# Attention scores of two units issued together, with the start and the first turning rearranged

## The diff under test

Two units to a step, and a new order around it.

The loop takes two units a step: scores of both, their rounds, then pv of the two units before. The rounds in the loop are spread over three groups. The turning of the next group's maxima moves from key tile 6 to key tile 4, and its copy from ScalarE to VectorE. The first turning goes into S instead of M. The second batch's two rows of ones are written by ScalarE at the start. The filler at the start is shorter and placed otherwise; one w_lo moves from GpSimd to VectorE, and GpSimd's other one waits for the first hT_lo. Statistics, normalization and conversions get other places.

```diff
-PIECES_IN = {u: 1 for u in range(NKT, NKT + 2 * PIECES)} | {3 * NKT: 2, 3 * NKT + 1: 3, 3 * NKT + 2: 3}
+PIECES_IN = {u: 1 for u in range(NKT - 3, 2 * NKT + 5)} | {2 * NKT + 6: 1, 2 * NKT + 7: 1, 3 * NKT: 2, 3 * NKT + 1: 2, 3 * NKT + 2: 2}
...
-             ("K", 3, 1): 2, ("V", 3, 0): 6, ("P", 3, CB): 1, ("V", 3, 1): 6, ("P", 3, SB): 1}
+             ("K", 3, 1): 2, ("V", 3, 0): 6, ("P", 3, CB): 2, ("V", 3, 1): 6, ("P", 3, SB): 2}
...
-STATS_AT = (None, ("Q", 0, 0), ("V", 1, 0))
-NORM_AT = (("K", 0, 1), ("K", 1, 0), ("V", 1, 1))
+STATS_AT = (None, ("V", 0, 0), ("V", 1, 0))
+NORM_AT = (("Q", 0, 0), ("K", 1, 0), ("V", 1, 1))
...
-TURN_AT = NKT - 2
+TURN_AT = NKT // 2
...
-STEP_ROUNDS = (2, 2, 2, 2, 2, 2, 0, 0) + (2, 2, 0, 0, 0, 0, 0, 0)
+STEP_ROUNDS = (2, 0, 2, 0, 2, 0, 0, 0) + (2, 0, 2, 0, 0, 0, 0, 0) + (2, 0, 2, 0, 0, 0, 0, 0)
...
+    def turned_m(g):
+
+        return S[:, 0:2, :] if g == 0 else M
...
-            if n == TURNED:
-
-                pe.wait_ge(mrow_ready, 1)
-
...
-            pe.wait_ge(max_done, rounds)
-            wait(pe, mrow_ready, g)
+            if g == 0:
+                pe.wait_ge(hT_full_ready, NCH * KT)
+                pe.wait_ge(hT_hi_ready, NCH * KT)
+            else:
+                pe.wait_ge(max_done, rounds)
+                wait(pe, mrow_ready, g)
...
-        pe.wait_ge(x_loaded[0], 16)
-        keep_clock(14, M[:, 0, 0:P])
+        keep_clock(9, M[:, 0, 0:P])
...
-                if use == ("S", 0, CA):
+                if use in (("P", 0, CA), ("S", 0, CA)):
+                    keep_clock(2, M[:, 0, 0:P])
+                if use == ("P", 0, SA):
                     turn_x(0, range(2))
-                if use == ("P", 0, SA):
+                if use == ("S", 0, SA):
                     turn_x(0, range(2, KT))
-                if use == ("S", 0, SA):
-                    keep_clock(4, M[:, 0, 0:P])
+                    keep_clock(2, M[:, 0, 0:P])
...
-        for u in range(UNITS):
+        for u in range(0, UNITS, 2):
             g, kt = u // NKT, u % NKT
-            rounds = rounds_of(u)
-            if kt > 0 or g == 0:
-                scores(u)
-                for n in rounds[:1]:
-                    max_scores(n)
+            rounds = [*rounds_of(u), *rounds_of(u + 1)]
+            if kt == 0 and g > 0:
+
+                pv(u - 2)
+            scores(u)
+            scores(u + 1)
+            for n in rounds:
+                max_scores(n)
...
             if u >= 2:
-                pv(u - 2)
-            if kt == 0 and g > 0:
-
-                scores(u)
-                for n in rounds[:1]:
-                    max_scores(n)
-            for n in rounds[1:2]:
-                max_scores(n)
-            if u >= 4 and u % 2 == 0:
+                if kt > 0 or g == 0:
+                    pv(u - 2)
+                pv(u - 1)
+            if u >= 4 and not direct((u - 4) // 2):
                 den((u - 4) // 2)
-            for n in rounds[2:]:
-                max_scores(n)
+            if kt == 0 and g > 0 and direct(u // 2 - 1):
+                den(u // 2 - 1)
...
-                turn_m(g + 1, rounds.start)
+                turn_m(g + 1, rounds_of(u + 1).stop)
...
+        for g in range(NHG, NG):
+            nc.scalar.activation(k_stack[g // NHG][STACK:STACK + 1, g % NHG, :, :],
+                                 ones[STACK:STACK + 1, 0:1].unsqueeze(2).broadcast_to([1, HG, SEQ]), ACT.Copy).then_inc(late_ones_ready, 1)
...
-            if kt == TURN_AT and g + 1 < NG:
-                copy_m(g + 1)
-            if kt == 5 and g >= 1:
+            if kt == 6 and g >= 1:
                 high_ctx(g - 1)
...
+        def copy_m(g):
+            dve.wait_ge(m_turned, g + 1)
+            dve.wait_ge(mrow_ready, g)
+            nc.vector.tensor_copy(q_stack[g // NHG][STACK:STACK + 1, g % NHG, :, :].rearrange("p h t -> p (h t)"),
+                                  M[0:1, :, :].rearrange("p h t -> p (h t)")).then_inc(mrow_ready, 1)
...
-        low_w()
+        low_w(0)
         split_x(0)
-        stats_x(1, range(CT // 2))
+        low_w(1)
...
-                if use == ("K", 0, 0):
-                    stats_x(1, range(CT // 2, CT))
+                if use[:2] == ("K", 0):
+                    stats_x(1, range(use[2] * CT // 2, (use[2] + 1) * CT // 2))
...
-            if kt == 6 and g >= 1:
+            if kt == 7 and g >= 1:
                 for half in range(OT):
                     low_ctx(g - 1, half)
...
+            if kt == TURN_AT + 1 and g + 1 < NG:
+                copy_m(g + 1)
...
-                for part in (1, 2):
-                    pool.wait_ge(w_hi_ready[part], 1)
-                    nc.gpsimd.tensor_tensor(w_lo[:, part, :, :], w_raw[:, part, :, :], w_hi[:, part, :, :].bitcast(FP32),
-                                            ALU.subtract).then_inc(w_lo_ready[part], 1)
+                pool.wait_ge(w_hi_ready[2], 1)
+                pool.wait_ge(hT_lo_ready, KT)
+                nc.gpsimd.tensor_tensor(w_lo[:, 2, :, :], w_raw[:, 2, :, :], w_hi[:, 2, :, :].bitcast(FP32),
+                                        ALU.subtract).then_inc(w_lo_ready[2], 1)
...
-        for g in range(NHG, NG):
-            ones_row(g)
-
```

More of the change, by code:

```diff
@@ L235, in build @@
         "rden_ready", "ctx_ready", "ctx_hi_ready", "ctx_lo_ready"))
+    late_ones_ready = sem("late_ones_ready")
     last_lo_ready, x1_in_psum = sem("last_lo_ready"), sem("x1_in_psum")
@@ L546, in turn_m @@
             pe.wait_ge(nmax_ready, g + 1)
-            pe.wait_ge(max_done, rounds)
-            wait(pe, mrow_ready, g)
+            if g == 0:
[4 more added lines that the diff above has]
+                wait(pe, mrow_ready, g)
             for r in range(HG * OT):
                 h, qt = r // OT, r % OT
-                mm = pe.transpose(M[0:1, r // 4, r % 4 * P:(r % 4 + 1) * P], nmax[:, g % 2, h, qt:qt + 1], ident[:, :])
+                mm = pe.transpose(turned_m(g)[0:1, r // 4, r % 4 * P:(r % 4 + 1) * P], nmax[:, g % 2, h, qt:qt + 1], ident[:, :])
             mm.then_inc(m_turned, 1)
@@ L560, in scores @@
                 pe.wait_ge(mrow_ready, g + 1)
-                pe.wait_ge(ones_ready, g + 1)
+                if g < NHG:
+                    pe.wait_ge(ones_ready, g + 1)
+                else:
+                    pe.wait_ge(late_ones_ready, g + 1 - NHG)
             wait(pe, exp_done, u - 1)
@@ L650, in _ @@
                 if use == FIRST_TURN:
-                    turn_m(0, TURNED)
+                    turn_m(0, 0)
         pe.wait_ge(hT_hi_ready, NCH * KT)
-        for u in range(UNITS):
+        for u in range(0, UNITS, 2):
             g, kt = u // NKT, u % NKT
-            rounds = rounds_of(u)
-            if kt > 0 or g == 0:
-                scores(u)
-                for n in rounds[:1]:
-                    max_scores(n)
+            rounds = [*rounds_of(u), *rounds_of(u + 1)]
[5 more added lines that the diff above has]
+                max_scores(n)
             if u == 2:
@@ L828, in evacuate, with copy_first_m @@
                 nc.scalar.activation(gate_raw[:, i - GA, :], bank, ACT.Copy).then_inc(bank_free[n % 2], 1)
[L830 to L833, removed]
+        def copy_first_m():
+            act.wait_ge(m_turned, 1)
+            nc.scalar.activation(q_stack[0][STACK:STACK + 1, 0, :, :].rearrange("p h t -> p (h t)"),
+                                 S[0:1, 0:2, :].rearrange("p h t -> p (h t)"), ACT.Copy).then_inc(mrow_ready, 1)
         def high_ctx(g):
@@ L857, in _ @@
                 if use == FIRST_TURN:
-                    copy_m(0)
+                    copy_first_m()
                 if use == ("V", 3, 0):
@@ L970, in take_max, with low_w @@
                 nc.vector.tensor_reduce(nmax[:, g % 2, :, :], half_max[:, g, :, :, :], AX.X, ALU.max, negate=True).then_inc(nmax_ready, 1)
-        def low_w():
-            dve.wait_ge(w_hi_ready[0], 1)
-            nc.vector.tensor_tensor(w_lo[:, 0, :, :], w_raw[:, 0, :, :], w_hi[:, 0, :, :].bitcast(FP32), ALU.subtract).then_inc(w_lo_ready[0], 1)
+        def low_w(part):
+            dve.wait_ge(w_hi_ready[part], 1)
+            nc.vector.tensor_tensor(w_lo[:, part, :, :], w_raw[:, part, :, :], w_hi[:, part, :, :].bitcast(FP32),
+                                    ALU.subtract).then_inc(w_lo_ready[part], 1)
         def split_x(ch):
```

## The program it belongs to

```python
mod = (silu(c) @ wmod).reshape(2, 6, 1, 512)
sa, ca, ga, sb, cb, gb = (mod[:, i] for i in range(6))
ga, gb = sign(ga) * maximum(abs(ga), 0.25), sign(gb) * maximum(abs(gb), 0.25)
h = layernorm(x) * (1 + ca) + sa                  # x: 2 x 1024 x 512
q, k, v = split(h @ Wqkv.T)                       # 16 heads of 32, taken across the batches
p = softmax(q @ k.T / sqrt(32))                   # over 1024 keys
x = x + ga * ((p @ v) @ Wproj.T + bproj)
h = layernorm(x) * (1 + cb) + sb
x = x + gb * (((silu(h @ Wg.T) * (h @ Wu.T))) @ Wd.T)   # hidden 1408, integer weights
```

## The kernel as it stood

| | |
|---|---|
| median of 3 runs | 210.65 us (210.57 to 211.04) |
| profiled execution, its own time | 212.42 us |
| its span on the slowest core | 210.8 us |
| busy: PE, DVE, ACT, POOL | 194.1, 132.7, 90.4, 104.5 us |
| filler products (L630) | 84 instructions, two for each product; 12.7 us |
| row maxima (L965) | 64, mean 688 ns |
| weight conversions (L1041) | 24, mean 880 ns (overlapping ones start 0.8 us apart) |
| gate weights, issue to landing | 14.5 us |
| rows of ones by GpSimd (L1189) | 4, mean 3508 ns |

### One profiled run, no edit

How to read it: one execution, slowest core, us unless ns; L and a number is a source line. 1 busy time by engine, 2 the same in 40 slices (tenths; PEclk the granted TensorE clock), 3 DMA queues, 4 the chain that set the end, 5 groups by cost and what they waited for, 6 DMA issues and landing times.

```text
span 210.8 us, 4549 instructions; the slowest of 8 cores (207.5 to 210.8 us)
## 1 busy us (share of the span) xinstructions
PE 194.1 (92%) x1476; PEld 149.1 (71%) x1476; DVE 132.7 (63%) x260; ACT 90.4 (43%) x133; POOL 104.5 (50%) x91
## 2 busy tenths in 40 slices
PE   5989779989999999899999999999999989999960
PEld 5967459968767997686664555556656788999940
DVE  5541997939977587767786299799923883111150
ACT  2013821531932653314395757687366053322210
POOL 7720376704650475069996769377644232222230
PEclk9999999999999999999999999999999999999995
DMA  4999994987975696319299980692000000000002
GB/s 65 306 295 324 358 336 112 233 173 213 214 236 188 135 219 164 131 22 224 58 232 307 331 325 10 222 319 111 0 3 0 3 3 0 3 0 0 3 5 103
DMA packets 8633, 31.54 MB, mean 150 GB/s; under 512 B 2080, under 2 KB 3104, under 8 KB 6816
## 3 DMA queue, kind: packets, MB, share of 16 engines
q1 hardware_dynamic: 6512, 27.80, 44.2%
q0 software_dynamic: 1024, 2.62, 5.8%
q10 hardware_dynamic: 1072, 0.80, 1.5%
HBM read 22.82 MB, written 0.52 MB: 111 GB/s over the span
## 4 chain that ended last, share of the span: by engine, by line
PE 78%; DVE 7%; issue 4%; DMA 3%; SPq 3%; ACT 2%; POOL 0%; DVEq 0%; ACTq 0%; POOLq 0%
PE S L565 9%; PE A L578 8%; PE S L721 8%; PE M L541 8%; PE M L630 5%; PE M L731 5%; PE A L594 4%; PE A L461 3%; DMA k_stack<-stage 3%; PE A L426 3%; PE A L452 3%; PE A L454 3%; PE A L453 3%; PE S L446 3%; SPq L279 3%
## 5 line engine op out<-in xcount | busy, mean ns | idle before, releaser
L965 DVE TENSOR_REDUCE half_max<-M 128x1 f32<-128x512 f32 x64 | 42.9, 688 | 18.3 <-PE M L541 17.2
L878 ACT ACTIVATE probs<-S 128x1024 f32<-128x1024 f32 x32 | 32.6, 1026 | 15.6 <-PE S L565 9.9
L1227 POOL TENSOR_TENSOR psum<-probs 128x1024 f32<-128x1024 f32 x12 | 28.6, 2382 | 15.0 <-ACT probs L878 14.6
L541 PE MATMUL M<-k_stack,q_stack 96*128 96x512 f32 x64 | 27.3, 429 | 1.3 <-DVE half_max L965 1.3
L565 PEld LDWEIGHTS S<-q_stack,k_stack 97*128 97x128 f32 x128 | 17.9, 188 | 9.2 <-issue 8.6
L565 PE MATMUL S<-q_stack,k_stack 97*128 97x256 f32 x128 | 22.5, 298 | 0.2
L1041 DVE TENSOR_SCALAR_CACHE_REDUCE ffn_w_r<-ffn_int 128x704 fp32r<-128x704 uint32 x24 | 20.1, 880 | 0.3 <-DMA ffn_int<-wd 0.3
L578 PE MATMUL A<-probs,v 128*32 128x256 f32 x256 | 19.6, 389 | 0.0
L721 PEld LDWEIGHTS S<-xs,ffn_w_r 128*128 128x128 f32 x144 | 18.3, 190 | 1.2 <-issue 0.5
L721 PE MATMUL S<-xs,ffn_w_r 128*128 128x256 f32 x144 | 18.7, 282 | 0.4 <-ACT gsil L904 0.4
L541 PEld LDWEIGHTS M<-k_stack,q_stack 96*128 96x128 f32 x64 | 12.0, 188 | 9.8 <-issue 9.4
(11 more groups left out here) (136 smaller groups left out, 389.9 us busy)
## 6 DMA issues: line engine op xcount, KB each, us to landing
wmod_sb<-wmod SPq DMA_DIRECT2D x6, 1024.0 KB, 10.8
xin<-x SPq DMA_DIRECT2D x4, 1024.0 KB, 10.2
k_stack<-stage SPq DMA_DIRECT2D x32, 128.0 KB, 4.0
ffn_int<-wg SPq DMA_DIRECT2D x1, 2816.0 KB, 14.5
ffn_int<-wu SPq DMA_DIRECT2D x1, 2816.0 KB, 21.3
ffn_int<-wd SPq DMA_DIRECT2D x1, 2816.0 KB, 13.1
k_stack<-stage POOLq DMA_DIRECT2D x16, 128.0 KB, 3.8
wp_raw<-wproj SPq DMA_DIRECT2D x1, 1024.0 KB, 7.3
```

Source lines behind the costliest of these rows:

```text
L541: pe.matmul(M[:, n % 2, :], q_stack[b][0:STACK, hg, h, qt * P:(qt + 1) * P], k_stack[b][0:STACK, hg, h, half * BANK:(half + 1) * BANK], st ...
L878: nc.scalar.activation(probs[:, u % PSLOTS, :, :].rearrange("p h t -> p (h t)"), S[:, u % 2 * 2:u % 2 * 2 + 2, :].rearrange("p h t -> p (h ...
L965: nc.vector.tensor_reduce(half_max[:, g, h, qt, half:half + 1], M[:, n % 2, :], AX.X, ALU.max).then_inc(max_done, 1)
L1227: nc.gpsimd.tensor_tensor(psum2[:, j % 2, :, :], probs[:, 2 * j % PSLOTS, :, :], probs[:, (2 * j + 1) % PSLOTS, :, :], ALU.add).then_inc(p ...
```

## On the chip

Run time went up by 2.8%.

The changed kernel takes 217.05 us (median of 4 runs, 216.43 to 217.52) against 210.84 us for the kernel before in the same comparison: a ratio of 1.0279, 95% interval 1.0224 to 1.0334. The profiled execution of the kernel before (212.42 us) lay above its own median, so the two spans, 210.8 and 215.0 us, differ by only 4.2 us.

The account below looks back on a forecast made before the run. TensorE was taken to bound the kernel over most of its span. Gains of 3.3 us at the start, 0.4 at the first turning and 1.1 in the loop summed to 4.8 us, giving 205.8 us, range 202.5 to 209.3.

Parts of the forecast that it names:

- VectorE's queue of about 27 us: Attention loop: conversions, maxima, copies and inversions on VectorE take about 27 us before the fourth group, starting close to today.
- The gain of pairing: Attention loop: pairing units saves about 0.34 us in each of 16 pairs, 5 us for TensorE alone; only 1.1 kept.
- The early gain of 3.3 us: Start: less filler gains some 1.5 us, the shorter hT_lo stretch about 2 us; 3.3 us carried to the attention loop.
- the hT_lo pair: Start: second pair of hT_lo products took 3.49 us during GpSimd's w_lo subtractions; about 2 us of that stretch should go.
- The first turning: Before the loop: 0.9 us wait for row maxima goes, against two more rounds in the last projections; net 0.4 us.
- The way to slower that the prediction named: Early gain lost waiting for key copies' transfers, VectorE's queue holding each group 2 to 3 us: 212 us; chance slower 0.08.

## Afterwards

### Why the prediction was wrong

**Main cause.** The change put VectorE's queue on TensorE's path, and in that queue two row multiplications of 0.69 us took 2.54 and 2.87 us, each held until an addition of GpSimd had ended. TensorE then stood still for 6.3 us before unit 24 (6.3 to 6.5 on all eight cores) and worked on at a lowered clock. With those two instructions moved four units later and nothing else, the time went from 1.0279 to 0.9942 of the kernel before, 3.4% or about 7.1 us (0.0337 of 210.84). With the two left in their place but each reading only one large operand from SBUF, they took 0.75 us beside the addition, the wait was 2.4 us and the time 1.0059 of the kernel before (213.58 us): most of the loss is the holding, the rest their standing ahead of the copy.

**The step that failed: VectorE's queue of about 27 us, ending where the fourth group starts today.** The prediction saw that the copies would stand behind conversions, maxima and inversions, and counted from the landing of the gate weights. From the first conversion at 117.02 to the end of the last copy at 148.53 it was 31.5 us. The two row multiplications stand in that queue too, and the prediction's list of it does not name them. At the 0.69 us of the kernel before, where GpSimd happened to pause, they would have been 1.3 us together; they took 5.3 (137.01 to 142.34). Without them the queue is 26.2 us, close to the forecast. The mechanism stood in the trace before, where a pair of VectorE subtractions (hT_lo) took 3.49 us beside a subtraction of GpSimd, against 0.68 for one alone; it was used for the start and not for the loop. The Trainium skill, page "SBUF — State Buffer", section "Who interferes with whom", says that a VectorE instruction with two SBUF inputs contends with a GpSimd instruction that reads SBUF, and that issue order decides which of the two is blocked. The traces agree: 0.69 us in a pause, 2.54 and 2.87 us beside additions that had begun first, 0.75 us beside an addition when the multiplication had only one large SBUF operand.

**What the sum had no term for: the clock.** Behind the wait of 6.3 us the granted clock averaged 0.73 over 8 us, and unit 26 started 6.5 us after unit 24 (6.7 on the mean of the cores). With the multiplications moved and the wait cut to 0.74 us the clock stayed at 2.4 GHz and the same step took 4.5 us. So about 2 us come on top of the wait. A run that filled all but 2.4 us of the wait with products took 217.85 us, no less; but its cores bear this out: where the clock stayed full the step took 4.5 us, where it fell, behind the same wait, 6.0 to 7.5.

**The gain of pairing: right.** The prediction put it at 5 us for TensorE alone. With the multiplications, the conversions and the copies all put back out of the way, units 0 to 24 took 37.6 us against 41.4 before, units 24 to 30 took 10.7 against 11.5, and the time was 0.9833 of the kernel before. From unit 24 on the loop has no rounds in either kernel, so those 0.8 us in three steps are the pairing's own; before that the rounds' new places count too, and no run separates the two. The loss is therefore not the paired order's.

**The early gain of 3.3 us: most of it was there at 28 us, about half at most at the loop.** With less filler the first modulation product began 1.7 us earlier (11.94 against 13.61), the hT_lo pair fell to 1.29 us as forecast, and the Q products began 2.9 us earlier (27.82 against 30.69). Then TensorE waited 1.0 us for the second chunk's normalization, which the change had moved behind Q, and the loop began 1.7 us earlier on this core, 1.0 us on the mean of the eight cores (103.2 to 102.2). In the profiles of the six further runs, all with the new start, that mean lay between 102.4 and 103.7, so how much of the gain reaches the loop stays open.

**The first turning: net about 0 instead of 0.4 us.** Its wait of 0.9 us went, and the modulation product before the last V projection began 2.4 us earlier (94.26 against 96.62); with the two added rounds 1.7 us were left at the loop.

**Not the copy's engine, and not the early conversions alone.** With the copies alone back on ScalarE the kernel took 217.21 us: ScalarE's copy of the context waited 4.7 us for the same queue, and unit 25 behind it waited as long. With the conversions back at unit 8 alone it took 217.81 us, and the wait before unit 24 was 6.5 us.

**The way to slower that the prediction named**, early gain lost to transfers and each group held back two to three microseconds by VectorE's queue, had the queue right but gave it 212 us; one group waited 6.3 us and another 1.4.

### What to carry to other kernels

When a copy that another engine needs is moved to a busier engine, count what stands ahead of it in program order, and look for each of those instructions at what the neighbour will be doing at its new time, not at its duration in the old trace. Here a VectorE operation on two SBUF tensors beside GpSimd's additions was priced by the addition's length; put such work behind the urgent work, or in a pause. Here a wait of 6.3 us on TensorE cost its own length and about 2 us more at a lower clock behind it.

### What the runs showed that I had not expected

- Time in which an instruction of VectorE is blocked by GpSimd counts as busy in the profile: 2.54 and 2.87 us instead of 0.69, with no wait listed. GpSimd's addition changed little (2.38 to 2.55 us).
- Conversions (0.88 us) and inversions (0.95 us) beside the same additions kept their durations.
- In a loop where TensorE is otherwise busy, waits of 2.4 us were followed by a lower clock on some cores (0.79 mean over the next 8 us) and not on others, within one run. A wait of 1.4 us was followed by a mean of 0.67 over the next 5.1 us on one core; one of 0.74 us by full clock on the core shown.
